# Identity multiplies into an unread PSUM bank in three waits of TensorE

## What was changed

`keep_busy(count)` multiplies the 128 x 128 identity by itself `count` times into the first 128 columns of bank 4, with no wait and no signal. It is called with 26 after the scores of the second group, with 13 after the second router product, and with 70 after the second count.

```diff
+            def keep_busy(count):
+
+                for _ in range(count):
+                    pe.matmul(bank[4][:, 0:P], ident[:, :], ident[:, :], start=True, stop=True)
+
...
             scores(0, 6)
             slot_counts(0, 7)
             scores(1, 1)
+            keep_busy(26)
 
             pe.wait_ge(q_made, 3)
             turn_normal(xn_tok, 2, 2, "xn", xn_turned)
             pe.wait_ge(q_made, 4)
             turn_normal(xn_tok, 3, 5, "xn", xn_turned)
             logits(1, 3)
+            keep_busy(13)
             slot_counts(1, 0)
+            keep_busy(70)
```

## The computation

```python
x = x + conv_ref(_gn(x))                      # four scans, out projection, fc
t = _to_tokens(x)
t = t + attn_ref(_ln_t(t))                    # e = score_w . tanh(fc_w h + fc_b); causal softmax average
xn = _ln_t(t)
logits = xn @ Wr + br                         # 8 experts, the best two taken
...
h = gelu(einsum('end,edh->enh', xe, W1) + b1) # each expert on its tokens
y = einsum('enh,ehd->end', h, W2) + b2
out = (weights * sel).sum(axis=1)
```

## The kernel as it stood

| | before |
|---|---|
| median of 3 runs | 1060.14 us (1058.1 to 1061.44) |
| profiled execution, its own time | 1060.9 us |
| its span | 1059.2 us |
| TensorE (PE) busy | 866.3 us, 82% |
| VectorE (DVE) busy | 915.9 us, 86% |
| ScalarE (ACT) busy | 599.9 us, 57% |
| GpSimd (POOL) busy | 872.4 us, 82% |
| mean granted TensorE clock | 0.920 of full |
| granted clock in slices 34 to 37 of 40 (each 26.5 us, from 874 us) | 0.9, 0.5, 0.5, 0.8 |

### Its profile

The page is one execution under the profiler, slowest core; times in us unless marked ns, Lnnn a source line. Parts: engine busy times, 40 slices in busy tenths (PEclk is TensorE's granted clock), DMA queues, the critical chain, the costliest instruction groups (busy, mean ns, idle before and its releaser), DMA issues.

```text
span 1059.2 us, 8880 instructions
## 1 busy us (share of the span) xinstructions
PE 866.3 (82%) x2467; PEld 406.7 (38%) x2467; DVE 915.9 (86%) x853; ACT 599.9 (57%) x981; POOL 872.4 (82%) x322
## 2 busy tenths in 40 slices
PE   5748888988898889888988898898989789408992
PEld 3313333433343334333333343233333235408992
DVE  6169999999999999999999999999999997516674
ACT  1455756665667565847575666666565445404551
POOL 3059999999999999999999999999999991653441
PEclk9779998999999999999999899999989889558997
DMA  3245356565746565655556353544565340112224
GB/s 89 118 202 181 142 198 164 199 167 196 202 185 179 198 170 215 180 201 164 209 154 238 110 210 120 200 158 162 182 221 197 119 139 1 41 40 59 66 62 132
DMA packets 58053, 163.33 MB, mean 154 GB/s; under 512 B 6548, under 2 KB 36644, under 8 KB 41620
## 3 DMA queue, kind: packets, MB, share of 16 engines
q1 hardware_dynamic: 55076, 158.03, 44.7%
q0 software_dynamic: 2272, 4.67, 1.3%
q10 hardware_dynamic: 656, 0.07, 0.0%
HBM read 147.00 MB, written 15.75 MB: 154 GB/s over the span
## 4 chain that ended last, share of the span: by engine, by line
DVE 33%; POOL 22%; PE 19%; issue 17%; ACT 5%; DMA 2%; DVEq 1%; SPq 0%; POOLq 0%; ACTq 0%
DVE ring L827 21%; POOL ring L464 12%; DVE ring L812 7%; PE y_ps L1201 6%; PE work L1151 3%; POOL dt L441 3%; POOL u L444 3%; POOL ring L455 3%; PE da_ps L1346 2%; PE y_ps L1354 2%; POOL slot_rows L508 1%; ACT da_ps L621 1%; ACT L568 1%; PE da_ps L1099 1%; ACT L572 1%
## 5 line engine op out<-in xcount | busy, mean ns | idle before, releaser
L464 POOL TENSOR_TENSOR ring<-ring,c_rep 128x2048 f32<-128x2048 f32 x127 | 572.4, 4529 | 28.5 <-DVE ring L827 28.4
L827 DVE TENSOR_TENSOR_SCAN ring<-da_ps,ring 128x1024 f32<-128x1024 f32 x256 | 570.4, 2268 | 5.3 <-ACT da_ps L621 5.3
L1201 PE MATMUL y_ps<-ring,ident 128*128 128x512 f32 x1024 | 486.8, 622 | 70.6 <-POOL ring L464 70.5
L621 ACT ACTIVATE da_ps<-dt,decay 128x512 f32<-128x512 f32 x512 | 330.0, 681 | 166.5 <-DVE ring L827 165.9
L1201 PEld LDWEIGHTS y_ps<-ring,ident 128*128 128x128 f32 x1024 | 196.9, 198 | 350.0 <-issue 231.6
L812 DVE TENSOR_TENSOR ring<-u_ps,b_rep 128x2048 f32<-128x2048 f32 x96 | 217.5, 2267 | 28.3 <-ACT u_ps L598 14.8
L1151 PE MATMUL work<-xpad,w_conv 128*128 128x512 f32 x256 | 127.3, 642 | 22.3 <-ACT xi L558 20.9
L455 POOL TENSOR_TENSOR ring<-u,b_rep 128x2048 f32<-128x2048 f32 x32 | 145.2, 4538 | 0.0
L1151 PEld LDWEIGHTS work<-xpad,w_conv 128*128 128x128 f32 x256 | 50.9, 204 | 94.9 <-issue 63.1
L737 ACT ACTIVATE ring<-da_ps,ring 128x128 f32<-128x128 f32 x156 | 44.5, 368 | 68.4 <-PE da_ps L1346 67.0
L514 POOL DMA_INDIRECT y_rows<-ring,idx_i x39 | 37.9, 972 | 53.5 <-DVE ring L1071 53.0
(11 more groups left out here) (217 smaller groups left out, 622.0 us busy)
## 6 DMA issues: line engine op xcount, KB each, us to landing
b_rep<-bc_rows SPq DMA_DIRECT2D x64, 1024.0 KB, 4.8
c_rep<-bc_rows SPq DMA_DIRECT2D x64, 1024.0 KB, 4.8
slot_rows<-pad_row SPq DMA_DIRECT2D x8, 1096.5 KB, 12.6
ring<-slot_rows SPq DMA_DIRECT2D x39, 64.5 KB, 1.9
xpad<-in_L_ffn_W_dram SPq DMA_DIRECT2D x1, 2048.0 KB, 10.4
c_rep<-y_rows SPq DMA_DIRECT2D x8, 256.0 KB, 5.1
bc_rows<-xdbl SPq DMA_DIRECT2D x16, 64.0 KB, 2.3
out_dram<-b_rep SPq DMA_DIRECT2D x4, 256.0 KB, 2.4
```

What stands on the lines that cost most here:

```text
L464: pool.tensor_tensor(ring[:, step % RING, :], ring[:, step % RING, :], c_rep[:, g, :], ALU.mult).then_inc(cmul_done, 1)
L621: act.activation(da_ps[:, CH * (2 * p + i):CH * (2 * p + i) + CH], dt[:, n % 2, d, :], ACT.Exp, scale=decay[:, place(n)[0], d, s:s + 1]).t ...
L827: dve.tensor_tensor_scan(h, a, h, 0.0, ALU.mult, ALU.add).then_inc(scan_done, 1)
L1201: ins = pe.matmul(y_ps[d][:, :], ident[:, :], ring[:, step % RING, CH * i:CH * i + CH], start=False, stop=(SG * g + i == S - 1))
```

## Timing with the edit

The kernel needs nearly the same time, 0.25% less.

The kernel with the change takes 1058.2 us (median of 22 runs, 1053.9 to 1060.6), the kernel before 1060.53 us (22 runs beside it). The ratio is 0.9975 with a 95% interval of 0.9964 to 0.9986, so 1.5 to 3.8 us are won, 2.65 us in the middle (the two medians lie 2.33 us apart). The profiled execution took 1058.98 us, its span is 1057.2 us.

What follows compares the result with a forecast made beforehand. The prediction took TensorE's half-clock pieces between its waits, from last scan to first expert tile, to lie on the path. Gains of 2.2 + 1.0 and about 0.4 sum to 3.6 us, giving 1056.5 us, range 1053 to 1061.

Steps and rivals of the forecast that it cites:

- the likeliest case: Whole kernel: faster by over 0.3%, chance 0.55; within 0.3% had 0.35, slower by over 0.3% had 0.10.
- What bounds the stretch: Last scan to first expert tile: engines alternate on the path, TensorE waits 9.47, 4.45 and 25.88 us, working at half clock between.
- The count, 2.2 us: Second count, 22 instructions on the path: shrinks from about 4.4 to about 2.2 us.
- Transposes and router product, 1.0 us: After the first filler: lose about 0.3 and 1.6 us if its clock survives, chance a little under half; counted as 1.0.
- The second filler "near the end of its gap": Ahead of the second count: 3.0 us at full clock, first few microseconds at half, ending near the end of 4.45 us.
- The first expert tile, 0.4 us: After the third filler: about 0.4 us won, mostly nothing, since that filler ends some 10 us before its gap does.
- The way to the other side: Clock never rises during the fillers: they take 12.0, 6.0 and 32 us, overrun by 2.5, 1.5 and 6; time 1070 us.

## Looking back

### Why the range held and the likeliest case did not

The main cause of the outcome, 1058.2 us against 1060.53: the 13 multiplies behind the router product bring TensorE's granted clock back from 0.50 to 1.00 in time for the second count of tokens per expert, which lies on the path to the scatters. The count takes 2.56 us in place of 4.90, a gain of 2.34 us. The way to the count's operand is 0.46 us shorter, as the eight transposes behind the first filler take 1.41 us in place of 1.96. The 13 start the count 0.94 us later than its operand would have let it, which is given back. The sum, 2.34 + 0.46 - 0.94 = 1.86 us, is the whole difference of the stretch in the two traces (26.44 and 24.58 us), and lies inside the timed 1.5 to 3.8 us.

That it is the clock was tested: with fillers of one moving column instead of 128, which kept TensorE busy for 5.00 of 5.00 us in the first wait and cut the second wait to 0.60 us, the clock stayed at 0.50, the count took 4.91 us, and the kernel took 0.9995 of the time before (0.9983 to 1.0008). With ten multiplies of full width in place of the 13 TensorE had no wait left ahead of the count, and the count still took 4.90 us, at 0.50. With the change, whose fillers have 128 columns, the clock was 0.50 from 904 to 906 us of the first filler and 1.00 from 907 to 912 us; in the one-column run, as busy, it stayed at 0.50 from 903 us to the end of the count. Busy time alone did not lift it here; what in the 128 columns does, no run takes apart.

Point by point:

- **What bounds the stretch.** That TensorE's short pieces between its waits lie on the path and run at half clock was right (0.50 from 904 to 958 us in the trace of the kernel before); the chain that ended last holds the router product and the count with and without the change.
- **The count, 2.2 us.** Right as a difference: 2.34 measured. Both of its ends were set too low, about 4.4 and 2.2 us where 4.90 and 2.56 were measured.
- **Transposes and router product, 1.0 us.** Too much. The transposes were put at 0.3 us, and the way to the count's operand became 0.46 us shorter. The product was given a little under half a chance of 1.6 us; it took 3.58 us as before in the trace of the change and in the four others with the same first filler. The clock had fallen to 0.50 by 915 us (0.83 in 913 to 914 us, 0.50 in 914 to 915), after TensorE had waited 1.98 us and done eight transposes.
- **The second filler "near the end of its gap".** This is the step that failed. It was costed at 3.0 us at full clock, with its first microseconds at half, in a wait of 4.45 us, and the sum has no term for an overrun; one of 1.5 us was set only for the case that the clock never rises. It took 5.59 us on the path, nearly all of it at half clock (0.50 from 918 to 923 us, 0.55 in 923 to 924), and started the count 0.94 us late. Had the product kept the clock, the filler would have started at it; the forecast left both open and then counted only the gain.
- **The first expert tile, 0.4 us.** Nothing. The third filler ended 10.25 us before TensorE went on with the first tile, as forecast, and the clock was at 0.50 by then. Without the third filler the kernel took 0.9978 of the time before, against 0.9975 with it.
- **The way to the other side**, the clock staying at half through all three fillers, did not happen. The second filler came close to it: 5.59 us where 6.0 were set for that case.

That the count ran at full clock nevertheless was in part luck. In all four traces with the 13 the clock rose only 0.8 to 1.4 us after the count's operand was there (an estimate from their windows of one microsecond: 0.55 in 923 to 924 us with the change, whose operand was there at 923.05). In them a filler that had ended with the wait, as forecast, would have ended before the clock came; the overrun that the sum left out is what reached it.

The forecast of 3.6 us was too high: the traces give 1.86, the timed runs 2.65. Of the 1.74 us that the traces fall short of it, the overrun is 0.94, the transposes and the product 0.54 and the first tile 0.4, and the count gave 0.14 more than forecast. The time, 1058.2 us, lies in the forecast range of 1053 to 1061, but so does the time before, 1060.53. The likeliest case, faster by over 0.3%, is not what the runs give: the gain is 0.25%, with an interval of 0.14 to 0.36%.

Each of the first two fillers was also run by itself: with the 13 alone the stretch was 1.07 us shorter and the kernel took 0.9985 of the time before (0.9975 to 0.9995); with the 26 alone 0.56 us shorter and 0.9991 (0.9979 to 1.0003), not clear of no change.

What stays open is the price of the lateness. With ten multiplies in place of thirteen the count started 0.05 us after its operand, but ran at half clock throughout, and that trace's stretch is 1.1 us longer than with 26 and 13; yet the timed runs of the two are not told apart (0.9977 and 0.9978). The mean granted clock of whole executions, in the median of twelve 0.923 with ten, 0.926 with thirteen and 0.924 with the 26 alone, leans to the clock mostly coming too late for ten, but single executions with ten spread from 0.919 to 0.931. In the four traces with the 13 the clock came 0.8 to 1.4 us after the operand; one profile of each kernel cannot show how often ten are enough.

### What to carry to other kernels

A filler is worth what the work behind it gains at the higher clock, less what the filler itself overruns, and behind a wait it has to be costed at the low clock, where the second filler ran nearly throughout: 0.22 us per instruction here (5.59 us for 26), against 0.11 at the full clock (15.88 us for 140, at 1.00 from 926 to 942 us). In the trace with ten in place of 13 the filler ended with the clock still at 0.50, and the count behind it gained nothing (4.90 us). Put it right ahead of work that lies on the path; one that ended 10 us earlier brought no gain that shows. And look at the granted clock, not at the busy time: with one moving column TensorE was busy for 5.00 of 5.00 us of a wait and still at 0.50.

### What the runs showed of the hardware that was not expected

The clock also fell while TensorE was working. With a third filler of 108 multiplies, which ended 1.67 us ahead of the first expert tile, the tile began at 1.00. TensorE worked 0.75 of the 2.00 us from 952 to 954, and then ran at 0.50 from 956 to 958 us though it was busy throughout from 954 on. In the trace of the change it fell in the first filler's first microsecond (0.71 in 903 to 904 us), after five microseconds of score and count products without a pause (5.00 of 5.00 us busy at 1.00 from 898 to 903 us), and rose within the same filler (1.00 from 907 us).
